# A graph-attention layer moved out of its own pipeline slot and spread over four feed-forward slots

## What was changed

The last layer loses its slot. `ORDER` lists feed-forward slots only, with a few empty ones in the ramps, and the last layer of a batch is done in the four slots that follow its third layer: the skip, its norm and the dot products in the first (`input_made`), scores, masks, exponentials and the first two cuts in the second (`scored`), the other cuts, the transposes and `P @ x` in the third (`cut_in`), `@ W`, elu, final norm and store in the fourth (`ended`). (P @ x) @ W takes the place of P @ (x @ W), and x @ (W a) that of (x @ W) @ a, with W a made once at the start. `b2` is added by one matmul of a matrix of ones with `b2`'s high and low rows, instead of on GpSimd. The full gelu goes back to the PSUM bank it was read from, so the next use of the bank waits for VectorE (`gl_done`) instead of ScalarE. All feed-forward norms are done on VectorE (before: two layers of three on GpSimd, but for the ramps). There are five batches of `feat` and `mask` instead of four, and one `prob` for layers 0 to 2 beside a `last_prob`.

```diff
-ORDER = (2, 1, 0, 3)
+def order_of_slots():
+    slots = [(0, 0), None, (0, 1), (1, 0), (0, 2), (1, 1), (2, 0)]
+    for r in range(3, B):
+        slots += [(0, r), (1, r - 1), (2, r - 2)]
+    return slots + [(1, B - 1), None, (2, B - 2), None, None, (2, B - 1)]
...
 # ScalarE, in block f of slot k
-                        if f >= 2 or before(is_ffn, k):
-                            act.wait_ge(gl_done, s.count(is_ffn, k, FT, f - 1))
-                        ac.activation(gh[:, i, :], fb[f % 2][:, :], ACT.Gelu, bias=b)
-                        ac.activation(gf[:, f % 2, :], fb[f % 2][:, :], ACT.Gelu, bias=b).then_inc(gelu_done, 1)
+                        ac.activation(gh[:, hidden(k, f), :], y, ACT.Gelu, bias=bias)
+                        ac.activation(y, y, ACT.Gelu, bias=bias).then_inc(gelu_done, 1)
+                    if f == 0:
...
+                        if scored(k) is not None:
+                            for t in range(NT):
+                                last_scores(scored(k), t)
+                        if ended(k) is not None:
+                            split_elu(ended(k))
...
 # VectorE
+                        v.tensor_tensor(gl[:, f % 2, :], fb[f % 2][:, :], gh[:, hidden(k, f), :].bitcast(f32),
+                                        ALU.subtract).then_inc(gl_done, 1)
...
+                        if scored_b is not None:
+                            for t in range(NT):
+                                last_masked_scores(scored_b, t)
+                        elif is_ffn(k - 1):
+                            ffn_moments(k)
+                    if f == 2 and is_ffn(k - 1):
+                        if scored_b is not None:
+                            ffn_moments(k)
+                        else:
+                            ffn_output(k)
...
+                        if cut_b is not None:
+                            cut(cut_b, 2)
...
+                        if scored_b is not None:
+                            cut(scored_b, 0)
+                        if cut_b is not None:
+                            cut(cut_b, 3)
...
+                        if made is not None:
+                            last_dots(made, 1)
+                        if scored_b is not None:
+                            cut(scored_b, 1)
...
 # TensorE
             def up(k, f):
-                    pe.wait_ge(gelu_done, s.count(is_ffn, k, FT, f - 1))
+                    pe.wait_ge(gl_done, FT * ffns(k) + f - 1)
...
             def down(k, f):
+                if f == 0:
+                    for i in range(2):
+                        te.matmul(yb[i][:, :], ones[:, :], b2_hl[:, l:l + 1, :].to_broadcast([P, 2, D]),
+                                  start=True, stop=False, skip_group_check=True)
...
+            def last_aggregate(k, t):
+                for d in range(DT):
+                    for i in range(NT):
+                        last = te.matmul(ab[d][:, t * P:(t + 1) * P], feat[b % HELD][:, i, d * P:(d + 1) * P],
+                                         last_prob[:, t, i * P:(i + 1) * P], start=(i == 0), stop=(i == NT - 1))
+            def features(b):
+                pe.wait_ge(last_agg_copied, DT * (b + 1))
+                for t in range(NT):
+                    for d in range(DT):
+                        last = te.matmul(ab[t // 2][:, (t % 2) * D:(t % 2 + 1) * D], agg_T[:, d, t * P:(t + 1) * P],
+                                         wg[:, d, :], start=(d == 0), stop=(d == DT - 1))
```

More of the change, by code:

```diff
@@ L25 @@
 TOP = 16
-STREAMS = LAYERS
-ORDER = (2, 1, 0, 3)
-ROUNDS = B + LAYERS - 1
-SLOTS = ROUNDS * LAYERS
+HELD = 5
 HIDDEN = 3
[L31 to L34, removed]
-def slot(j):
[L39 to L43, removed]
-def is_ffn(j):
-    return slot(j) is not None and slot(j)[0] < FFN_LAYERS
@@ L50, in is_last @@
[L50 to L55, removed]
-def is_first(j):
[L59 to L77, removed]
@@ L80, in hidden @@
-def hidden(k, f):
[L82 to L113, removed]
@@ L116, in run_steps @@
-def run_steps(engine, step):
-    for k in range(FIRST_STEP, SLOTS + 1):
-        step(Step(k))
+def order_of_slots():
[3 more added lines that the diff above has]
+    return slots + [(1, B - 1), None, (2, B - 2), None, None, (2, B - 1)]
+ORDER = order_of_slots()
+FIRST_STEP = -4
+LAST_STEP = len(ORDER) + 3
+def slot(j):
+    return ORDER[j] if 0 <= j < len(ORDER) else None
+def is_ffn(j):
+    return slot(j) is not None
@@ new lines, in is_first, with is_third, batch, ffns @@
+def is_first(j):
+    return is_ffn(j) and slot(j)[0] == 0
+def is_third(j):
+    return is_ffn(j) and slot(j)[0] == FFN_LAYERS - 1
+def batch(j):
+    return slot(j)[1]
+def ffns(j):
+    return sum(1 for m in range(max(0, min(j, len(ORDER)))) if is_ffn(m))
+def hidden(k, f):
+    return (FT * ffns(k) + f) % HIDDEN
+def input_made(k):
+    return batch(k - 1) if is_third(k - 1) else None
+def scored(k):
+    return batch(k - 2) if is_third(k - 2) else None
+def cut_in(k):
+    return batch(k - 3) if is_third(k - 3) else None
@@ L159, in gnn_kernel @@
         waited = sb("waited", [P, NT])
[L162 to L167, removed]
+        feat = [sb(f"feat{q}", [P, NT, D]) for q in range(HELD)]
+        mask = [sb(f"mask{q}", [P, NT, N], bf16) for q in range(HELD)]
+        prob = sb("prob", [P, NT, N])
+        last_prob = sb("last_prob", [P, NT, N])
+        scratch = sb("scratch", [P, N])
         hid = [sb(f"hid{i}", [P, NT, D]) for i in range(2)]
@@ L200, in gnn_kernel @@
         weights_lo = sem("weights_lo")
-        x_loaded = sem("x_loaded")
-        adj_loaded = sem("adj_loaded")
+        x_loaded = [sem(f"x_loaded{q}") for q in range(HELD)]
+        adj_loaded = [sem(f"adj_loaded{q}") for q in range(2)]
         diag_loaded = sem("diag_loaded")
@@ L296, in _ @@
                 sp.dma_start(dst, src).then_inc(consts_loaded, 16)
+            for rows in b2_rows:
+                sp.dma_start(rows, b2.rearrange("l d -> (l d)").partition_broadcast(1)).then_inc(consts_loaded, 16)
             with nc.allow_non_contiguous_dma(reason="one small load of a bias, turned"):
@@ L306, in load_chunk, with load_x, step @@
                 sp.dma_start(dst, src).then_inc(weights_in[c % 2], 16)
-            for c in range(4):
-                load_chunk(c)
[L311 to L327, removed]
+            def load_x(b):
+                if b >= HELD:
+                    sp.wait_ge(stored, 16 * (b - HELD + 1))
+                elif b >= 3:
+                    sp.wait_ge(weights_lo, len(chunks))
+                sp.dma_start(feat[b % HELD][:, :, :], x_v[b]).then_inc(x_loaded[b % HELD], 16)
+            for c in range(2):
+                load_chunk(c)
+            for b in range(3):
+                load_x(b)
+            for c in range(2, len(chunks)):
+                load_chunk(c)
+            def step(k):
+                b = ended(k)
+                if b is not None:
+                    sp.wait_ge(fin_norm, b + 1)
+                    sp.dma_start(out_v[b], feat[b % HELD][:, :, :]).then_inc(stored, 16)
+                if is_first(k + 3) and batch(k + 3) >= 3:
+                    load_x(batch(k + 3))
+            for k in range(FIRST_STEP, LAST_STEP + 1):
+                step(k)
             sp.wait_ge(stored, 16 * B)
@@ L365, in normalise @@
[L365 to L372, removed]
-                pool.drain()
-                g.tensor_tensor(rows, rows, gamma, ALU.mult)
-                pool.drain()
-                g.tensor_tensor(rows, rows, beta, ALU.add).then_inc(pool_norm, 1)
@@ new lines, in diagonal_masks, with step @@
+            def diagonal_masks(b):
+                pool.wait_ge(diag_loaded, 16 * NT * (b + 1))
+                may_wait()
+                for t in range(NT):
+                    diag = mask[b % HELD][:, t, t * P:(t + 1) * P]
+                    g.tensor_scalar(diag, diag, 0.0, -MASKED, ALU.is_le, ALU.mult).then_inc(diag_made, 1)
+            def step(k):
+                if is_first(k + 4):
+                    load_adjacency(batch(k + 4))
+                if is_third(k):
+                    load_diagonal(k)
+                if is_first(k + 2):
+                    for t in range(2):
+                        masks(batch(k + 2), t)
+                if is_ffn(k - 1):
+                    pool.wait_ge(ffn_var, ffns(k))
+                    power("ffn").then_inc(ffn_rstd, 1)
+                b = input_made(k)
+                if b is not None:
+                    pool.wait_ge(ffn_norm, b + 1)
+                    may_wait()
+                    g.dma_start(feat[b % HELD][:, :, :], x_v[b], accum_op=ALU.add).then_inc(skip_added, 16)
+                if is_ffn(k + 1):
+                    pool.wait_ge(att_var, ffns(k + 2))
+                    power("att").then_inc(att_rstd, 1)
+                if is_first(k + 2):
+                    for t in range(2, NT):
+                        masks(batch(k + 2), t)
+                if ended(k) is not None:
+                    pool.wait_ge(fin_var, ended(k) + 1)
```

(142 more changed lines are left out.)

749 lines of the change are left out of this document (312 added, 437 removed).

## The computation

```python
# layers 0 to 2, for l in range(3); mask = adjacency or identity
si, sj = x @ attn_w[l, :d], x @ attn_w[l, d:]
scores = leaky_relu(si[:, :, None] + sj[:, None, :] + attn_b[l], 0.2)
attn = softmax(where(mask, scores, -inf))
h = layernorm(x + attn @ x, g1[l], beta1[l])
x = layernorm(h + gelu(h @ W1[l] + b1[l]) @ W2[l] + b2[l], g2[l], beta2[l])
...
x = _layernorm(x_in + x)          # the skip
# the last layer
Wh = x @ W
e = leaky_relu((Wh @ a1)[:, :, None] + (Wh @ a2)[:, None, :], 0.2)
P = softmax(where(adj > 0, e, NEG_INF))
P = where(P < 16th largest of its row, 0, P)
out = _layernorm(x + elu(P @ Wh))
```

## Where the time went without the edit

| | before |
|---|---|
| median of 3 runs | 2366.39 us (2361.78 to 2368.82) |
| the profiled execution's own time | 2363.72 us |
| its span | 2362.0 us |
| TensorE matmul busy | 1934.9 us (82%), 11008 instructions |
| VectorE busy | 1729.8 us (73%), 5060 instructions |
| ScalarE busy | 1273.5 us (54%), 2169 instructions |
| GpSimd busy | 827.2 us (35%), 700 instructions |
| chain that ended last | PE 40%, issue 23%, DVE 14%, ACT 10%, POOL 6% |

### Its profile

One profiled execution on the slowest core, in us unless ns is written; L12 is line 12 of the kernel. 1 busy time (PEld: TensorE's weight loads), 2 busy tenths in 40 slices (PEclk: granted clock), 3 DMA queues, 4 the chain that ended last, 5 costly groups with the idle time before them and its releaser, 6 DMA issues.

```text
span 2362.0 us, 32570 instructions
## 1 busy us (share of the span) xinstructions
PE 1934.9 (82%) x11008; PEld 1668.3 (71%) x11008; DVE 1729.8 (73%) x5060; ACT 1273.5 (54%) x2169; POOL 827.2 (35%) x700
## 2 busy tenths in 40 slices
PE   2587979888888988888898888889888898989653
PEld 1476868777777877777787777768777777867553
DVE  3456775877768687786868788686878868696765
ACT  2445555566465556646555664655566465555432
POOL 2212133343544334354433425344342534411110
PEclk9798989999999999999999999999999999999776
DMA  5100000001000100100010010101001010100010
GB/s 162 36 10 10 19 12 10 10 21 19 12 19 12 28 10 21 19 12 19 12 27 10 21 18 12 27 4 28 10 20 19 12 27 3 27 3 12 10 20 18
DMA packets 51718, 47.32 MB, mean 20 GB/s; under 512 B 13792, under 2 KB 49888, under 8 KB 51552
## 3 DMA queue, kind: packets, MB, share of 16 engines
q0 software_dynamic: 26112, 18.88, 5.8%
q1 hardware_dynamic: 25440, 26.36, 3.4%
HBM read 47.33 MB, written 8.39 MB: 24 GB/s over the span
## 4 chain that ended last, share of the span: by engine, by line
PE 40%; issue 23%; DVE 14%; ACT 10%; POOL 6%; POOLq 3%; DVEq 2%; DMA 1%; SPq 1%; ACTq 0%
PE yb L879 13%; PE fb L865 12%; PE ab L847 9%; PE tb L800 4%; DVE prob L651 3%; DVE hid L651 3%; POOL feat L367 3%; PE ab L896 2%; ACT L510 2%; ACT prob L467 1%; POOL feat L376 1%; ACT gh L510 1%; POOLq L375 1%; ACT gf L511 1%; DVE feat L600 1%
## 5 line engine op out<-in xcount | busy, mean ns | idle before, releaser
L693 DVE TENSOR_TENSOR gl<-gf,gh 128x512 fp32r<-128x512 f32 x384 | 273.9, 714 | 378.2 <-ACT gf L511 347.4
L879 PE MATMUL yb<-w2h,gh 128*128 128x256 f32 x1536 | 449.8, 293 | 48.3 <-DVE gl L693 48.3
L879 PE MATMUL yb<-w2h,gl 128*128 128x256 f32 x1536 | 437.7, 285 | 0.0
L879 PE MATMUL yb<-w2l,gh 128*128 128x256 f32 x1536 | 437.3, 285 | 0.0
L510 ACT ACTIVATE gh<-fb,b_col 128x512 fp32r<-128x512 f32 x384 | 263.5, 686 | 287.6 <-PE fb L865 245.7
L847 PE MATMUL ab<-feat,prob 128*128 128x256 f32 x1536 | 356.0, 385 | 15.5 <-issue 9.5
L879 PEld LDWEIGHTS yb<-w2h,gh 128*128 128x128 f32 x1536 | 297.2, 193 | 84.1 <-DVE gl L693 70.7
L847 PEld LDWEIGHTS ab<-feat,prob 128*128 128x128 f32 x1536 | 288.3, 193 | 61.4 <-issue 25.0
L865 PE MATMUL fb<-hTh,w1h 128*128 128x512 f32 x768 | 267.2, 429 | 59.1 <-ACT gf L511 57.4
L477 ACT ACTIVATE prob<-tb 128x512 f32<-128x512 f32 x256 | 148.3, 592 | 304.5 <-PE tb L800 304.3
L879 PEld LDWEIGHTS yb<-w2l,gh 128*128 128x128 f32 x1536 | 297.4, 194 | 11.9
(11 more groups left out here) (91 smaller groups left out, 3582.2 us busy)
## 6 DMA issues: line engine op xcount, KB each, us to landing
mask<-in_adj POOLq DMA_DIRECT2D x16, 512.0 KB, 5.5
feat<-in_x SPq DMA_DIRECT2D x16, 512.0 KB, 4.0
feat<-in_x POOLq DMA_DIRECT2D x16, 512.0 KB, 6.2
out<-wh SPq DMA_DIRECT2D x16, 512.0 KB, 2.9
feat<-in_L_gnn_W SPq DMA_DIRECT2D x12, 512.0 KB, 4.1
mask<-in_adj POOLq DMA_DIRECT2D x64, 32.0 KB, 2.2
attn_b_w<-in_L_gnn_attn_w SPq DMA_DIRECT2D x1, 768.0 KB, 4.7
g_b<-in_L_gnn_g SPq DMA_DIRECT2D x2, 384.0 KB, 7.3
```

Of the source, the lines that this page charges most:

```text
L693: v.tensor_tensor(gl[:, f % 2, :], gf[:, f % 2, :], high, ALU.subtract)\
L879: last = te.matmul(rows, g[:, i, t * P:(t + 1) * P], w[:, l, f, :], start=(f == 0 and n == 0 and t % 2 == 0), stop=(f == FT - 1 and n == 2 ...
```

## Forecast, written ahead of the run

The prediction took TensorE to bound the kernel, with about 18 us idle in a 137.2 us round. Rounds of 129 us save 8 us in about 13 rounds, 104 us, less some 20 us: 2282 us, range 2215 to 2365.

## On the chip

The kernel now needs 14.3% more time.

The changed kernel took 2704.45 us (median of 4 runs, 2693.35 to 2715.18) beside 2364.77 us of the kernel before: a ratio of 1.1435, 95% interval 1.1384 to 1.1485. It is slower by 340 us. The prediction of 2282 us, faster, missed the direction too.

The account below looks back on a forecast made before the run.

Parts of the forecast that it names:

- TensorE bounds the kernel; spread out, it reaches 93% busy and a round takes 129 us.: Steady part: TensorE, 119 us busy of a 137.2 us round, reaches 93% once the slot is spread, saving 8 us a round.
- put at 120 us of a round: TensorE, steady part: 119 us a round, plus 2 us of ones matmuls, less about 1 us of dropped transposes.
- a good and a bad stretch: Old trace, TensorE: 19.14 of 20 us busy from 1080 us at clock 1.00; 33.29 of 40 from 1140 us at 0.91.
- Cutting, masking and dot products are what TensorE waits for.: Attention slot, 1140 to 1180 us: VectorE is busy for 32.95 of 40 us with work that TensorE waits for.
- The residual now also holds a PSUM bank, which couples the two engines more tightly.: Gelu's residual: the PSUM bank stays held until VectorE has read it, coupling TensorE and VectorE; no size given.
- VectorE, with the norms back from GpSimd, has 109 us of work in a round.: VectorE: 106.6 us a round, plus 6.7 us of norms, less about 4 us of products and an elu pass.
- A norm operation took 0.42 us as predicted: VectorE: 16 norm operations of two slots return from GpSimd, 0.42 us each, 6.7 us a round.
- the predicted 0.33 us: TensorE: six added ones matmuls of 512 columns per round, some 0.33 us each, so 2 us.
- The 20 us taken off for the start and the empty slots: Both ends: some 20 us off the 104 us saving, for constants prepared ahead of the weights and empty slots at the end.
- The other side: VectorE, in order and loaded evenly, holds back every residual; TensorE stays at 83% and the kernel takes about 2450 us.: Strongest way to slower (chance of slower 0.16): residuals held back as from 1140 to 1180 us, a round takes 144 us.
- the sum: Whole kernel: 8 us saved in about 13 rounds, 104 us, less some 20 us, giving 2282 us.

## Afterwards

### Why the prediction was wrong

**The main cause.** The change makes the kernel 340 us slower (2704.45 against 2364.77 us) because the feed-forward blocks now wait for ScalarE and VectorE, and not because there is more to do. TensorE's idle time grew from 427 to 659 us and its busy time by 110 us; the largest work added to it, the matmuls of `b2`, takes 30.4 us. Two parts were measured. Writing the full gelu back to its PSUM bank, so that the next up matmuls wait for VectorE's residual, costs 105 us: with that one part undone (and `b2` left out of the result) the changed kernel took 2599.46 us, and that part alone made the kernel before 108 us slower (2474.26 against 2366.08 us). The other 235 us go with the last layer's steps, which now stand in queues that the feed-forward blocks need. With the full gelu in SBUF, leaving out the last layer shortened a round from 157.0 to 115.7 us; the last layer's share of a round, 41.3 us, would have to be 21.7 us to match the old round of 137.4 us. The larger part that was measured is ScalarE's queue: moving three of the last layer's copies behind the next gelu, with the same work, took the time from 2599.46 to 2543.59 us; leaving out 97 us of its steps on ScalarE gave 93 us, leaving out 173 us of its cuts on VectorE only 49 us. The three savings come to 198 of the 235 us if they add, which was not measured; what the rest is stays open. The trace shows two places that no run changed on its own, here in the slot that ends a batch in the changed kernel:

```profile
1336.30 1.41 DVE L545 BATCH_NORM_STATS2 stats_fin<-feat 128x6 f32<-128x256 f32 x4
...
1338.34 0.69 DVE L662 TENSOR_TENSOR gl<-fb,gh 128x512 fp32r<-128x512 f32 x1
...
1339.08 1.22 PE L868 MATMUL fb<-hTh,w1h 128*128 128x512 f32 x2 [4.93 <-DVE gl L662]
...
1344.06 1.08 ACT L495 ACTIVATE hTh<-tb 128x512 fp32r<-128x512 f32 x2 [10.04 <-PE tb L766]
```

TensorE waits 4.93 us for a residual that VectorE makes behind the statistics of the last layer's final norm. And ScalarE idles 10.04 us ahead of its copies of the next slot's transposed tiles (`hTh`), with the slot's last gelu behind them; in all it waits 359.7 us there, 216.9 us in the kernel before. With the full gelu in SBUF that wait was 311.0 us with the last layer and 202.8 us without it, and leaving out the cuts (315.8 us) or the three steps on ScalarE (305.0 us) left it about as long.

**The order of a queue.** The Trainium skill states in "PSUM — Partial Sum Buffer", Engine vs sequencer instructions, that ScalarE, VectorE and GpSimd work off their queues strictly first in, first out. The trace agrees: ScalarE idled 6.70 us for the last layer's transposes, copied them from 1275.81 to 1276.90 us, and began the gelu behind them, which needs none of them, at 1276.78 us.

**"TensorE bounds the kernel; spread out, it reaches 93% busy and a round takes 129 us."** This is the step that failed. TensorE fell to 78% busy in the steady part (1407.63 of 1800 us), and a round took 163.0 us. Its work, put at 120 us of a round, took 1407.63 / 1800 x 163.0 = 127.5 us, at a granted clock of 0.91 instead of 0.96. The prediction picked a rate between a good and a bad stretch of the old trace (19.14 of 20 and 33.29 of 40 us busy) as if idle time were a matter of how evenly VectorE's load is laid. The old slot without feed-forward blocks was more than idle time of TensorE: ScalarE waited there for transposes and copied them at a time when no gelu stood behind. Its timeline in the kernel before, with the gelu writes at both ends of the slot and the copies of the last layer's tiles (L477) between them:

```profile
1134.96 0.68 ACT L510 ACTIVATE gh<-fb,b_col 128x512 fp32r<-128x512 f32 x1
...
1148.94 1.09 ACT L477 ACTIVATE prob<-tb 128x512 f32<-128x512 f32 x2 [5.02 <-PE tb L800]
...
1161.20 0.60 ACT L477 ACTIVATE prob<-tb 128x512 f32<-128x512 f32 x1 [4.22 <-PE tb L800]
...
1163.12 0.69 ACT L510 ACTIVATE gh<-fb,b_col 128x512 fp32r<-128x512 f32 x1
```

Spread over feed-forward slots, such a copy stands ahead of a gelu: with 6.70 us of idle time and two copies between them, the gelus of blocks 3 and 4 start 1276.78 - 1267.88 = 8.9 us apart, while in the trace of the changed kernel TensorE does one down and one up block between 1401.48 and 1404.57 us, in 3.1 us. The bad stretch, 1140 to 1180 us, was also read as the slot without feed-forward work, though gelu starts again at 1163.12 us.

**"Cutting, masking and dot products are what TensorE waits for."** For the dot products this was so, and the change removed most of that wait: TensorE's transposes of them waited 148.6 us for VectorE before and 34.8 us after. All its transposes together waited 287.5 us before and 132.5 us after. But its up and down matmuls, which waited 57.4 us for gelu and 48.3 us for the residual, now wait 405.5 and 91.0 us for the residual, and that is more than twice what was gained.

**"The residual now also holds a PSUM bank, which couples the two engines more tightly."** The mechanism was seen and given no price. It measured 105 to 108 us. TensorE waited 405.5 us for the residual at the up matmuls of the changed kernel; before, it waited there 57.4 us, for gelu.

**"VectorE, with the norms back from GpSimd, has 109 us of work in a round."** The size was near: 1160.19 / 1800 x 163.0 = 105 us. A norm operation took 0.42 us as predicted, a `b2` matmul 0.32 us against the predicted 0.33 us. These terms were right and did not set the time. The 20 us taken off for the start and the empty slots were not measured on their own.

**"The other side: VectorE, in order and loaded evenly, holds back every residual; TensorE stays at 83% and the kernel takes about 2450 us."** The direction came true, at a worse rate than the bad stretch (78%), and only in part in this way. TensorE does wait for residuals, but VectorE itself idles 752.6 us for gelu ahead of them (347.4 us before). Moving two cuts to where VectorE idles changed nothing (2717.73 against 2704.45 us).

**What the sum left out: the clock.** With more and longer waits of TensorE its granted clock fell too, from a mean of 0.941 to 0.900. With the two levels of 1.2 and 2.4 GHz that is 2 x 0.059 x 2362.0 = 279 us at the lower level before and 2 x 0.100 x 2704.5 = 541 us after. The same 1536 matmuls with `gl` took 437.7 us before and 464.9 us after. So a part of the 340 us is matmuls that take longer, and not idle time. The Trainium skill says in "TensorE: Matmul & The Clock Gate", What's actually happening, that "the default state is throttled, and activity releases the throttle"; the trace agrees: the granted clock fell behind TensorE's waits, and with the last layer left out and TensorE 90% busy the steady part ran at 0.99.

### What to carry to other kernels

A slot in which the bounding engine idles may be where the other engines do what must not stand ahead of its next input. Before spreading such a slot, list for every in-order queue what will stand ahead of each short producer (here gelu), and what that will wait for. Busy shares do not show it: VectorE at 64% and ScalarE at 46% held a TensorE at 78%. Where a result is written back to the PSUM bank it came from, the bank is free only after the third engine has read it, so price the buffer that was saved by the run-ahead that it gave.

### What the runs showed of the hardware

Two things were not expected. The granted clock fell after short waits: each of the changed kernel's eleven falls to 1.2 GHz from 1100 to 1400 us came during a wait of TensorE of 2.5 to 5.3 us at the up or down matmuls, or within 1.6 us of its end; five other waits of 2.6 to 3.2 us there brought no fall. And VectorE's total went down (1729.8 to 1699.4 us) though the norms came back to it, because other operations got shorter or fell away: the products for the scores took 482 ns each to `prob` and 753 ns to `hid` before and take 436 ns now, all to `prob`. The residual takes 688 ns, from PSUM, where it took 714 ns from SBUF. In the kernel before, writing the full gelu to PSUM was enough for 688 ns; but in the changed kernel it takes 689 ns with the full gelu back in SBUF, so reading PSUM is not the only way to the shorter time. Which of the other changes shortened either operation was not tried.
